# Attention kernel: 64-row score matmuls, 1024-column maxima, two score banks, values issued in pairs of steps

## Chip, cores and metric

One core of one Trainium2 chip. The metric is device microseconds (us) of one execution; a run's time and the span of its profile are given where they are used.

## What is computed

A small vision tower for 8 images. Each image is embedded into 1024 tokens of width 128 (a 29-wide feature times a matrix, plus a position code), and a class token stands ahead of them. Two layers of softmax attention with 8 heads of width 16 follow, then a mixture of 64 experts, two of which each token goes to. Only the attention is touched by the change:

```
scores = einsum('bshc,bthc->bhst', q, k) * factor
attn   = softmax(scores, axis=-1)
ctx    = einsum('bhst,bthc->bshc', attn, v)
```

All of it is kept near fp32 precision: queries and keys are split into a high and a low part that TensorE multiplies in its rounded fp32 format, and the values are multiplied in fp32.

## The kernel before

**Slots, heads, steps.** The 16 attentions (8 images, 2 layers) are run one after another as 16 slots. A slot has 8 heads of 8 steps, 64 steps in all, numbered t; step c of head h handles one block of 128 tokens against all 1024. In each step TensorE does three things, in the order written out in `pe_slot` (L598 to L632):

- `maxima` (L447): two matmuls of 512 columns with the queries as weights. VectorE takes the largest score of each row out of them (L885 to L888), one reduction of 512 columns per matmul. This runs three heads ahead of the scores, since the row maxima must be known before the exponentials (they go through a transpose, `turn_maxima`, and a DMA into a spare row of the stacked queries).
- `scores` (L462): two matmuls of 512 columns, now with the keys as weights, so that the scores come out transposed and with the maxima already taken off. ScalarE turns each into exponentials in the tile `pr` (L816).
- `values` (L473): four fp32 matmuls of 256 columns with 32-column weights, side by side in four column strips of the array, for the step before. They wait for that step's exponentials. An fp32 matmul shows as two instructions, so a step has 8 of them.

The two matmuls of a kind alternate with the other kind: maxima, score, maxima, score, values.

**Operands.** Two heads share a 128-row tile `qst`: the even head lies in rows 0 to 63, the odd one in rows 64 to 127. The keys have a tile `kst` for each head with the other half zero, so that every matmul runs over 128 rows and the zeros take the other head out.

**Banks.** TensorE's results lie in eight banks of 512 fp32 columns. Three hold scores, in turn, three hold maxima, one (`psV`) the running values of a head, and one (`psX`) everything else. A matmul into a bank waits until the engine that reads it has freed it: maxima on VectorE (semaphore `p1u`), scores on ScalarE (`exp`).

**The other work.** The next slot's preparation (projections, norms), the last slot's finish and the routing to experts are spread over the steps by a table of due steps (`STEP`, L50). At a due step, TensorE does its part behind the values (I call this a turn), in `psX`; ScalarE or VectorE takes it out in the same step of its own order (VectorE one step later), and the next turn waits for that (semaphore `xfree`). Examples: `q0`, `q1`, `k0`, `k1` at steps 28, 29, 31, 32 (L514), `o0`, `o1` at 6 and 7 (L569), `tv` at step 3 of each head for the head before (L487, L488), `tm` at step 1 of each head (L460). VectorE's order in a step (`dve_slot`, L1085) is: the first reduction of maxima, the other work due, the second reduction. ScalarE's (`act_slot`, L806) is: the two exponentials, then the other work due.

After the 16 slots come the routing of the last image and the experts (from about 2283 us), which the change does not touch.

Of the kernel before, what the change touches and what calls it, by code (L numbers as in the profile page):

```python
# [7 lines left out]
ALU = mybir.AluOpType  # L8
ACT = mybir.ActivationFunctionType
AX_X = mybir.AxisListType.X  # L10
F32 = mybir.dt.float32
F32R = mybir.dt.float32r
# [4 lines left out]
P = 128  # L17
D = 128
H = 8
C = D // H  # L20
B = 8
S = 1024
NC = S // P
# [13 lines left out]
def later(n):  # L37

    return not (isinstance(n, int) and n == 0)

OUT_OF_BOUNDS = float(1 << 20)
HALF = 64
# [80 lines left out]
def build(nc, x, cls_tok, pe, tokW, wq1, wk1, wv1, bq1, bk1, bv1, wo1, bo1,  # L123
# [3 lines left out]
    with ctx:  # L127
        def sb(name, shape, dt=F32):
            return ctx.enter_context(nc.sbuf_tensor(name, shape, dt))
# [55 lines left out]
        qst = sb("qst", [P, H // 2, S], F32R)  # L185
        kst = sb("kst", [P, H, S], F32R)
        zrow = sb("zrow", [NC, P])
# [4 lines left out]
        bdp = sb("bdp", [P, 2, 2, H], F32R)  # L192
        mxu = sb("mxu", [P, 2, H, NC, 3])
        mr = sb("mr", [P, H, NC], F32R)
        mT = sb("mT", [NC, 2, P], F32R)
        pck = sb("pck", [P, H, NC])
        pr = sb("pr", [P, 4, S])
# [72 lines left out]

        def bank_free(u):

            before = u - 3 if u >= 3 else max(v for v in range(UNITS) if v % 3 == u) - UNITS
            return before + 1


# [25 lines left out]
        def _(sp):  # L302
# [15 lines left out]
            for h in range(H):  # L318

                p0 = HALF * (h % 2) + GRP  # L320
                sp.dma_start(kst[p0:p0 + 1, h, :].bitcast(F32), mT[:, 0, :].bitcast(F32)).then_inc(s["minus"], 16)

# [4 lines left out]
            def stack(p, z=None):  # L327

                for p0 in (GRP, HALF + GRP):
                    sp.dma_start(qst[p0:p0 + 1, p, :].bitcast(F32), zrow[:, :]).then_inc(s["stk%d" % p], 16)  # L330
                if z is not None:
                    sp.wait_ge(s["xfree"], z.turn("k1") + 1)
                for h in (2 * p, 2 * p + 1):
                    for src, dst, parts in ((qh, qst[:, p, :], (0, 1)), (ql, qst[:, p, :], (2,)),
                                            (kh, kst[:, h, :], (0, 2)), (kl, kst[:, h, :], (1,))):
                        for r in parts:
                            p0 = HALF * (h % 2) + C * r
                            sp.dma_start(dst[p0:p0 + C, :].bitcast(F32),
                                         src[C * h:C * h + C, :].bitcast(F32)).then_inc(s["stk%d" % p], 16)
# [97 lines left out]
        def _(pe_):  # L437
# [9 lines left out]
            def maxima(n, h, c, i):  # L447

                if h % 2 == 0 and c == 0 and i == 0:
                    pe_.wait_ge(s["stk%d" % (h // 2)], STK * (n + 1))  # L450
                u = U_HEAD * h + 2 * c + i
                if u >= 3 or later(n):
                    pe_.wait_ge(s["p1u"], UNITS * n + (TAKEN_0 + bank_free(u)))
                pe_.matmul(ps[:, 3 + u % 3, :], qst[:, h // 2, c * P:(c + 1) * P], kst[:, h, 512 * i:512 * i + 512],  # L454
                           start=True, stop=True).then_inc(s["p1"], 1)

# [5 lines left out]
            def scores(n, h, c, i):  # L462

                u = U_HEAD * h + 2 * c + i
                if c == 0 and i == 0 and h % 2 == 0:
                    for r in range(2):
                        pe_.wait_ge(s["mrow%d" % r], 16 * (n * (H // 2) + h // 2 + 1))
                if u >= 3 or later(n):
                    pe_.wait_ge(s["exp"], UNITS * n + bank_free(u))
                pe_.matmul(ps[:, u % 3, :], kst[:, h, c * P:(c + 1) * P],  # L470
                           qst[:, h // 2, 512 * i:512 * i + 512], start=True, stop=True).then_inc(s["p2"], 1)

# [125 lines left out]
            def pe_slot(z):  # L598
                n = z.n
                w = z.k % 2  # L600
                for h in range(H):
                    for c in range(NC):
                        t = NC * h + c
                        for i in range(2):
# [4 lines left out]
                            scores(n, h, c, i)  # L609
                        if c >= 1:  # L610
                            values(n, w, h, c - 1)
                        elif h >= 1:
                            values(n, w, h - 1, NC - 1)
                        elif z.prev:
                            values(z.n - 1, 1 - w, H - 1, NC - 1)
                        if c == 1 and h + 2 < H:
# [28 lines left out]
            z = Outside(2 * B)  # L645
            values(z.n - 1, 1, H - 1, NC - 1)
            turn_values(z, z.n - 1, H - 1, "tv7")
# [55 lines left out]
        def _(act):  # L703
# [102 lines left out]
            def act_slot(z):  # L806
                n = z.n
                for h in range(H):
                    for c in range(NC):
                        t = NC * h + c  # L810

                        for i in range(2):
                            act.wait_ge(s["p2"], UNITS * n + 2 * t + i + 1)
                            if i == 0 and (t >= 4 or z.prev):
                                act.wait_ge(s["av"], n * T_ATT + t - 3)
                            act.activation(pr[:, t % 4, 512 * i:512 * i + 512], ps[:, (2 * t + i) % 3, :], ACT.Exp,  # L816
                                           scale=SCALE).then_inc(s["exp"], 1)
# [47 lines left out]
        def _(dve):  # L865
# [18 lines left out]

            def maxima(n, w, h, c, i):  # L885
                u = U_HEAD * h + 2 * c + i
                dve.wait_ge(s["p1"], UNITS * n + u + 1)
                dve.tensor_reduce(mxu[:, w, h, c, i:i + 1], ps[:, 3 + u % 3, :], AX_X, ALU.max).then_inc(s["p1u"], 1)  # L888

            def row_maxima(n, w, h):  # L890
                dve.wait_ge(s["p1u"], UNITS * n + (TAKEN_0 + U_HEAD * (h + 1)))
                dve.tensor_reduce(mr[:, h, :], mxu[:, w, h, :, :], AX_X, ALU.max).then_inc(s["mr"], 1)

            def class_key(n, w, h):

                dve.wait_ge(s["mr"], n * H + h + 1)
                dve.tensor_tensor(pck[:, h, :], mxu[:, w, h, :, 2], mr[:, h, :].bitcast(F32),
                                  ALU.subtract).then_inc(s["pd"], 1)
# [30 lines left out]
            def prepare(z, name, link):  # L929
# [50 lines left out]
                elif name == "ck":  # L980
                    dve.tensor_reduce(mxu[:, w, :, :, 2], psX[:, 0:2 * NC * H].rearrange(
                        "p (c i h) -> p h c i", i=2, h=H), AX_X, ALU.add).then_inc(s["xfree"], 1)
# [102 lines left out]
            def dve_slot(z):  # L1085
# [4 lines left out]
                for h in range(H):  # L1090
                    for c in range(NC):
# [3 lines left out]
                        if h + 3 < H:  # L1095
                            maxima(n, w, h + 3, c, 0)
                        elif z.nxt:
                            maxima(z.n + 1, 1 - w, h + 3 - H, c, 0)
                        if c == 0 and h + 2 < H:
# [25 lines left out]
                        if z.prev and z.k in (3, 0):  # L1125
                            for name in DVE_ROUTE:
                                if t == STEP[name]:
                                    route(z, name, rlink)
                        if h + 3 < H:
                            maxima(n, w, h + 3, c, 1)  # L1130
                        elif z.nxt:
                            maxima(z.n + 1, 1 - w, h + 3 - H, c, 1)

# [4 lines left out]
            for h in range(3):  # L1138
                for c in range(NC):
                    for i in range(2):  # L1140
                        maxima(0, 0, h, c, i)
                if h < 2:
                    row_maxima(0, 0, h)
                    class_key(0, 0, h)
# [315 lines left out]
```

## Time and profile before

| | |
|---|---|
| median of 3 runs | 2952.05 us (2951.22 to 2953.53) |
| profiled execution, span from first to last instruction | 2951.3 us |
| granted TensorE clock, mean of the span | 0.945 |
| opening, up to the first score | 113 us |
| slots 0 to 14 | 1967.5 us |
| last slot | 109 us |
| routing of the last image, experts, output | 761 us |

The page lists no other time of the profiled execution than its span, which lies 0.75 us under the median of the runs. Engines are called PE (TensorE), PEld (its weight loads), DVE (VectorE), ACT (ScalarE), POOL (GpSimd). In the chain of waits a piece runs from the end of what came before to its own end. In the timeline a matmul is drawn from its start, and its end is modelled.

### The profile page before, as it was taken

What the parts mean: (1) busy time and instruction counts of PE and PEld (TensorE: products, weight loads), DVE (VectorE), ACT (ScalarE), POOL (GpSimd) and SP (SyncE); (2) the same over time, 40 slices, a digit from 0 to 9 for tenths busy, and PEclk for the clock granted to TensorE, in tenths of its full rate; (3) what the DMA queues carried; (4) which work ended last, traced back from release to release, by engine and by line L of the source; (5) the groups of instructions that cost most, each with busy time, mean ns of one, the idle gap of its engine ahead of it and who ended that gap; (6) DMA issues with size and microseconds to landing.
All of it is one profiled execution on the core that took longest, in us unless ns stands there. A gap on an engine that the chain in (4) does not pass through costs nothing.

```text
span 2951.3 us, 59587 instructions
## 1 busy us (share of the span) xinstructions
PE 2546.8 (86%) x17992; PEld 1561.3 (53%) x17992; DVE 1908.3 (65%) x4529; ACT 1615.6 (55%) x3289; POOL 733.3 (25%) x1090
## 2 busy tenths in 40 slices
PE   3889999999999999999999999999971999999100
PEld 2445555555555555555555555555531999999100
DVE  2767777787878778777878878777832444444122
ACT  1356776666677666667776666776650444444000
POOL 2152010333401032431103143100234111111666
PEclk9999999999999999999999999999985999999555
DMA  1363102121120212111121212111001454555343
GB/s 35 64 165 80 34 13 45 23 50 31 34 34 13 36 23 50 32 34 24 24 35 22 39 33 41 24 23 34 21 6 46 145 161 151 156 154 159 93 91 72
DMA packets 142013, 173.47 MB, mean 59 GB/s; under 512 B 27831, under 2 KB 101058, under 8 KB 141744
## 3 DMA queue, kind: packets, MB, share of 16 engines
q1 hardware_dynamic: 122288, 122.76, 18.8%
q0 software_dynamic: 19456, 47.37, 5.9%
q8 instruction: 138, 2.26, 0.3%
q14 instruction: 131, 1.07, 0.1%
HBM read 71.26 MB, written 51.91 MB: 42 GB/s over the span
## 4 chain that ended last, share of the span: by engine, by line
PE 68%; issue 12%; POOL 7%; DVE 6%; ACT 5%; DMA 1%; SPq 1%; DVEq 0%; ACTq 0%; POOLq 0%
PE ps L454 15%; PE psV L480 14%; PE ps L470 12%; PE ps L682 8%; PE ps L672 3%; PE psX L514 2%; PE ps L673 2%; PE ps L674 2%; ACT pr L816 2%; POOL slots_in L1328 2%; DVE mxu L888 2%; ACT N L713 1%; POOL G L1395 1%; PE psX L528 1%; POOL N L1395 1%
## 5 line engine op out<-in xcount | busy, mean ns | idle before, releaser
L888 DVE TENSOR_REDUCE mxu<-ps 128x1 f32<-128x512 f32 x2048 | 1350.2, 683 | 437.5 <-PE ps L454 430.2
L816 ACT ACTIVATE pr<-ps 128x512 f32<-128x512 f32 x2048 | 1109.1, 594 | 496.1 <-PE ps L470 493.4
L454 PE MATMUL ps<-kst,qst 128*128 128x512 f32 x2048 | 931.8, 459 | 11.1 <-DMA kst<-kl 5.9
L470 PE MATMUL ps<-qst,kst 128*128 128x512 f32 x2048 | 810.9, 398 | 7.8 <-DMA qst<-mT 6.9
L480 PE MATMUL psV<-pr,vt 128*32 128x256 f32 x8192 | 656.9, 392 | 3.1 <-ACT avs L725 2.7
L454 PEld LDWEIGHTS ps<-kst,qst 128*128 128x128 f32 x2048 | 393.9, 193 | 245.8 <-DVE mxu L888 168.0
L470 PEld LDWEIGHTS ps<-qst,kst 128*128 128x128 f32 x2048 | 388.4, 191 | 76.8 <-issue 15.6
L480 PEld LDWEIGHTS psV<-pr,vt 128*32 128x32 f32 x8192 | 162.5, 108 | 377.1 <-issue 349.8
L1300 POOL TENSOR_TENSOR Ut<-vcb,pck 128x128 f32<-128x128 f32 x128 | 50.7, 405 | 930.0 <-ACT pck L709 918.1
L682 PE MATMUL ps<-ctxT,pr 128*128 128x128 f32 x2048 | 238.9, 275 | 0.0
L682 PEld LDWEIGHTS ps<-ctxT,pr 128*128 128x128 f32 x2048 | 236.1, 192 | 1.4
L1189 DVE TENSOR_TENSOR hb<-ps,x 128x512 f32<-128x512 f32 x64 | 44.2, 691 | 260.8 <-PE ps L682 260.8
L860 ACT ACT_TABLE_LOAD x32 | 41.1, 1283 | 291.1 <-PE ps L674 291.1
L860 ACT ACTIVATE pr<-ps,b1t 128x512 f32<-128x512 f32 x256 | 153.3, 697 | 0.4
L1328 POOL DMA_INDIRECT slots_in<-x,sidx x144 | 140.7, 977 | 45.9 <-issue 45.9
L1379 POOL DMA_DIRECT2D slots_out<-hb x64 | 48.2, 753 | 417.0 <-DVE hb L1189 398.3
L672 PE MATMUL ps<-kh,qh 128*128 128x512 f32 x256 | 116.1, 454 | 1.4
L673 PE MATMUL ps<-kh,ql 128*128 128x512 f32 x256 | 102.4, 400 | 0.0
L674 PE MATMUL ps<-kl,qh 128*128 128x512 f32 x256 | 102.0, 399 | 0.0
L1249 POOL TENSOR_TENSOR sm<-st 128x9 f32<-128x9 f32 x32 | 6.8, 212 | 327.4 <-DVE st L925 326.1
L672 PEld LDWEIGHTS ps<-kh,qh 128*128 128x128 f32 x256 | 79.7, 311 | 11.4 <-ACT pr L860 10.9
L673 PEld LDWEIGHTS ps<-kh,ql 128*128 128x128 f32 x256 | 81.0, 316 | 0.1
(222 smaller groups left out, 2580.9 us busy)
## 6 DMA issues: line engine op xcount, KB each, us to landing
qst<-qh SPq DMA_DIRECT2D x256, 64.0 KB
kst<-kh SPq DMA_DIRECT2D x256, 64.0 KB
slots_in<-G POOLq DMA_DIRECT2D x64, 256.0 KB, 5.0
N<-slots_in SPq DMA_DIRECT2D x64, 256.0 KB, 4.3
nT<-in_w SPq DMA_DIRECT2D x64, 256.0 KB, 4.5
ctxT<-in_w SPq DMA_DIRECT2D x64, 256.0 KB, 2.6
slots_out<-hb POOLq DMA_DIRECT2D x64, 256.0 KB, 3.9
qst<-ql SPq DMA_DIRECT2D x128, 64.0 KB
```

Of the source, the lines that this page charges most:

```text
L454: pe_.matmul(ps[:, 3 + u % 3, :], qst[:, h // 2, c * P:(c + 1) * P], kst[:, h, 512 * i:512 * i + 512], start=True, stop=True).then_inc(s[" ...
L470: pe_.matmul(ps[:, u % 3, :], kst[:, h, c * P:(c + 1) * P], qst[:, h // 2, 512 * i:512 * i + 512], start=True, stop=True).then_inc(s["p2"], 1)
L480: mm = pe_.matmul(psV[32 * j:32 * j + 32, 0:256], vt[:, w, c, h, :], pr[:, t % 4, 256 * j:256 * j + 256], start=(c == 0), stop=(c == NC - 1))
L514: mm = pe_.matmul(psX[:, :], (wq if name[0] == "q" else wk)[:, a, :], nT[:, 1 + 4 * i:5 + 4 * i, :].rearrange("p c s -> p (c s)"), start=T ...
L672: pe_.matmul(ps[:, f, :], w1h[i][:, f:F:FC], xh[i], start=True, stop=False)
L673: pe_.matmul(ps[:, f, :], w1l[i][:, f:F:FC], xh[i], start=False, stop=False)
L674: pe_.matmul(ps[:, f, :], w1h[i][:, f:F:FC], xl[i], start=False, stop=True).then_inc(s["hp"], 1)
L682: mm = pe_.matmul(ps[:, 4 + i, c * P:(c + 1) * P], hid[i][:, f, c * P:(c + 1) * P], w2t[i][:, f, :], start=(f == 0), stop=(f == FC - 1))
L816: act.activation(pr[:, t % 4, 512 * i:512 * i + 512], ps[:, (2 * t + i) % 3, :], ACT.Exp, scale=SCALE).then_inc(s["exp"], 1)
L860: act.activation(hid[i][:, f, :], ps[:, f, :], ACT.Gelu_apprx_tanh, bias=b1t[:, f, bass.ds(e, 1)]).then_inc(s["gl"], 1)
L888: dve.tensor_reduce(mxu[:, w, h, c, i:i + 1], ps[:, 3 + u % 3, :], AX_X, ALU.max).then_inc(s["p1u"], 1)
L1328: pool.indirect_dma_start(out=slots_in, out_offset=bass.IndirectOffsetOnAxis(ap=sidx[:, c, k:k + 1], axis=0), in_=x2[:, c, :], in_offset=N ...
```

## The change

Queries and keys of a head are now multiplied over that head's 64 rows alone, so two heads share a `kst` tile. A maxima tile is 1024 columns (two banks) with one reduction and one semaphore step; two such tiles take four banks. Two banks are left for scores in place of three. The values of two steps are issued at every even step, behind the scores, and none at odd steps. VectorE's order in a step loses the second reduction at its end.

```diff
-        kst = sb("kst", [P, H, S], F32R)
+        kst = sb("kst", [P, H // 2, S], F32R)
...
-        mxu = sb("mxu", [P, 2, H, NC, 3])
+        mxu = sb("mxu", [P, 2, H, NC, 2])
...
             # maxima, on PE
-                u = U_HEAD * h + 2 * c + i
-                if u >= 3 or later(n):
-                    pe_.wait_ge(s["p1u"], UNITS * n + (TAKEN_0 + bank_free(u)))
-                pe_.matmul(ps[:, 3 + u % 3, :], qst[:, h // 2, c * P:(c + 1) * P], kst[:, h, 512 * i:512 * i + 512],
-                           start=True, stop=True).then_inc(s["p1"], 1)
+                m = NC * h + c
+                if i == 0 and (m >= 2 or later(n)):
+                    pe_.wait_ge(s["p1u"], T_ATT * n + (TAKEN_0 + m - 1))
+                half = slice(HALF * (h % 2), HALF * (h % 2) + HALF)
+                mm = pe_.matmul(ps[:, 2 * (m % 2) + i, :], qst[half, h // 2, c * P:(c + 1) * P],
+                                kst[half, h // 2, 512 * i:512 * i + 512], start=True, stop=True)
+                if i == 1:
+                    mm.then_inc(s["p1"], 1)
...
             # scores, on PE
-                if u >= 3 or later(n):
-                    pe_.wait_ge(s["exp"], UNITS * n + bank_free(u))
-                pe_.matmul(ps[:, u % 3, :], kst[:, h, c * P:(c + 1) * P],
-                           qst[:, h // 2, 512 * i:512 * i + 512], start=True, stop=True).then_inc(s["p2"], 1)
+                if u >= 2 or later(n):
+                    pe_.wait_ge(s["exp"], UNITS * n + u - 1)
+                half = slice(HALF * (h % 2), HALF * (h % 2) + HALF)
+                pe_.matmul(ps[:, 4 + u % 2, :], kst[half, h // 2, c * P:(c + 1) * P],
+                           qst[half, h // 2, 512 * i:512 * i + 512], start=True, stop=True).then_inc(s["p2"], 1)
...
             # pe_slot
-                        if c >= 1:
-                            values(n, w, h, c - 1)
-                        elif h >= 1:
-                            values(n, w, h - 1, NC - 1)
-                        elif z.prev:
-                            values(z.n - 1, 1 - w, H - 1, NC - 1)
+                        for back in (2, 1) if c % 2 == 0 else ():
+                            if c >= 2:
+                                values(n, w, h, c - back)
+                            elif h >= 1:
+                                values(n, w, h - 1, NC - back)
+                            elif z.prev:
+                                values(z.n - 1, 1 - w, H - 1, NC - back)
...
             # maxima, on DVE
-                dve.tensor_reduce(mxu[:, w, h, c, i:i + 1], ps[:, 3 + u % 3, :], AX_X, ALU.max).then_inc(s["p1u"], 1)
+                dve.tensor_reduce(mxu[:, w, h, c, 0:1], ps[:, 2 * (m % 2):2 * (m % 2) + 2, :].rearrange(
+                    "p b s -> p (b s)"), AX_X, ALU.max).then_inc(s["p1u"], 1)
...
             # dve_slot: the call at the end of a step goes, the one at its start covers both halves
-                            maxima(n, w, h + 3, c, 0)
+                            maxima(n, w, h + 3, c)
...
-                        if h + 3 < H:
-                            maxima(n, w, h + 3, c, 1)
-                        elif z.nxt:
-                            maxima(z.n + 1, 1 - w, h + 3 - H, c, 1)
```

The DMAs that fill `kst` keep their number and their place in SP's order. The clearing of `kst` on POOL at the start covers half as much. ScalarE's exponentials read banks 4 and 5 in turn, and its waits are unchanged.

## Rows read from the trace of the kernel before

**Rows 1.** The page, part 1: busy time, share of the span, instructions.

```profile
PE 2546.8 (86%) x17992; PEld 1561.3 (53%) x17992; DVE 1908.3 (65%) x4529; ACT 1615.6 (55%) x3289; POOL 733.3 (25%) x1090
```

**Rows 2.** Windows: slots 0 to 14, slot 2 alone; then clock, DMA share, GB/s.

```profile
113.40:2080.90 1967.50, 1911.36 (x13877) 1022.57 (x13876) 1539.06 (x3675) 1325.07 (x2802) 446.41 (x749) 0.99 0.20 38
```

```profile
382.70:509.30 126.60, 124.57 (x903) 65.81 (x902) 98.67 (x223) 88.84 (x188) 10.84 (x32) 1.00 0.16 28
```

**Rows 3.** Groups by line and form: busy us, mean ns | idle before, releasers.

```profile
L888 DVE TENSOR_REDUCE mxu<-ps 128x1 f32<-128x512 f32 x2048 | 1350.2, 683 | 437.5 <-PE ps L454 430.2
L816 ACT ACTIVATE pr<-ps 128x512 f32<-128x512 f32 x2048 | 1109.1, 594 | 496.1 <-PE ps L470 493.4 <-issue 0.5
...
L761 ACT ACTIVATE qh<-psX,bq 128x512 fp32r<-128x512 f32 x16 | 11.0, 689 | 20.4 <-PE psX L514 20.4
...
L1047 DVE TENSOR_REDUCE pk<-oh 128x18 f32<-128x1152 f32 x8 | 10.8, 1345 | 20.0 <-POOL oh L1318 20.0
...
L981 DVE TENSOR_REDUCE mxu<-psX 128x64 f32<-128x128 f32 x16 | 4.6, 285 | 3.7 <-PE psX L524 3.7
...
L986 DVE COPY pcT<-psX 128x64 f32<-128x64 f32 x16 | 2.9, 180 | 4.5 <-PE psX L543 4.5
```

**Rows 4.** Chain of waits, a step of slot 6 without a turn: start, us, what.

```profile
1018.82 0.43 PE ps L454
1019.25 0.23 PE ps L470
...
1019.94 0.57 PE psV L480 x8
```

**Rows 5.** Chain: values followed by another matmul group of 32-column weights.

```profile
1028.73 0.57 PE psV L480 x8
1029.30 0.44 PE psX L547 x16
```

**Rows 6.** Timeline, start of a step: a matmul from a standing start; two exponentials.

```profile
1000.16 0.50 PE L454 MATMUL ps<-kst,qst 128*128 128x512 f32 x1
...
1001.02 1.08 ACT L816 ACTIVATE pr<-ps 128x512 f32<-128x512 f32 x2 [0.62 <-PE ps L470]
```

**Rows 7.** Chain, steps 6 to 7 of slot 3: o0 ends at 523.65, then o1.

```profile
523.65 0.24 PE ps L454
...
524.53 0.69 DVE G L1013
...
525.26 1.16 PE psX L569 x8
```

**Rows 8.** Chain, steps 2 to 3 of slot 3: tv7 taken out, then ct0.

```profile
515.38 0.28 DVE U L905
...
516.46 0.63 PE psX L563 x4
```

**Rows 9.** Chain, steps 31 to 32 of slot 3: k0 taken out, then k1.

```profile
575.15 0.75 DVE kl L978
...
575.95 1.12 PE psX L514 x2
```

**Rows 10.** Chain, a tv turn of slot 6, right behind the values.

```profile
1010.71 0.26 PE psX L487
1010.97 0.11 PE psX L488
```

**Rows 11.** Chain, step 14 of slot 3: a turn over 29 rows, then maxima over 128.

```profile
538.31 1.08 PE psX L500 x8
539.39 0.44 PE ps L454
```

**Rows 12.** Chain, experts: 32 matmuls of 128 columns, weights loaded for each.

```profile
2290.87 3.57 PE ps L682 x32
```

**Rows 13.** Windows around a stall at the end of slot 4; then clock, DMA share, GB/s.

```profile
777.30:780.70 3.40, 1.65 (x12) 0.83 (x12) 1.75 (x5) 0.70 (x2) 2.49 (x4) 1.00 0.51 101
780.70:784.10 3.40, 3.40 (x19) 1.55 (x14) 1.71 (x4) 1.91 (x4) 2.68 (x3) 0.50 0.71 134
```

More of the change, by code:

```diff
@@ L269, in build @@
         TAKEN_0 = 1024
-        def bank_free(u):
-            before = u - 3 if u >= 3 else max(v for v in range(UNITS) if v % 3 == u) - UNITS
-            return before + 1
         def slots(eng, slot):
@@ L320, in _ @@
                 p0 = HALF * (h % 2) + GRP
-                sp.dma_start(kst[p0:p0 + 1, h, :].bitcast(F32), mT[:, 0, :].bitcast(F32)).then_inc(s["minus"], 16)
+                sp.dma_start(kst[p0:p0 + 1, h // 2, :].bitcast(F32), mT[:, 0, :].bitcast(F32)).then_inc(s["minus"], 16)
             def load_tokens(b):
@@ L334, in stack @@
                     for src, dst, parts in ((qh, qst[:, p, :], (0, 1)), (ql, qst[:, p, :], (2,)),
-                                            (kh, kst[:, h, :], (0, 2)), (kl, kst[:, h, :], (1,))):
+                                            (kh, kst[:, p, :], (0, 2)), (kl, kst[:, p, :], (1,))):
                         for r in parts:
@@ L645, in _ @@
             z = Outside(2 * B)
-            values(z.n - 1, 1, H - 1, NC - 1)
+            for back in (2, 1):
+                values(z.n - 1, 1, H - 1, NC - back)
             turn_values(z, z.n - 1, H - 1, "tv7")
@@ L815, in act_slot @@
                                 act.wait_ge(s["av"], n * T_ATT + t - 3)
-                            act.activation(pr[:, t % 4, 512 * i:512 * i + 512], ps[:, (2 * t + i) % 3, :], ACT.Exp,
+                            act.activation(pr[:, t % 4, 512 * i:512 * i + 512], ps[:, 4 + i, :], ACT.Exp,
                                            scale=SCALE).then_inc(s["exp"], 1)
@@ L883, in _, with maxima @@
             dve.wait_ge(s["cls"], 16)
-            def maxima(n, w, h, c, i):
-                u = U_HEAD * h + 2 * c + i
-                dve.wait_ge(s["p1"], UNITS * n + u + 1)
-                dve.tensor_reduce(mxu[:, w, h, c, i:i + 1], ps[:, 3 + u % 3, :], AX_X, ALU.max).then_inc(s["p1u"], 1)
+            def maxima(n, w, h, c):
+                m = NC * h + c
+                dve.wait_ge(s["p1"], T_ATT * n + m + 1)
+                dve.tensor_reduce(mxu[:, w, h, c, 0:1], ps[:, 2 * (m % 2):2 * (m % 2) + 2, :].rearrange(
+                    "p b s -> p (b s)"), AX_X, ALU.max).then_inc(s["p1u"], 1)
             def row_maxima(n, w, h):
-                dve.wait_ge(s["p1u"], UNITS * n + (TAKEN_0 + U_HEAD * (h + 1)))
+                dve.wait_ge(s["p1u"], T_ATT * n + (TAKEN_0 + NC * (h + 1)))
                 dve.tensor_reduce(mr[:, h, :], mxu[:, w, h, :, :], AX_X, ALU.max).then_inc(s["mr"], 1)
@@ L896, in class_key @@
                 dve.wait_ge(s["mr"], n * H + h + 1)
-                dve.tensor_tensor(pck[:, h, :], mxu[:, w, h, :, 2], mr[:, h, :].bitcast(F32),
+                dve.tensor_tensor(pck[:, h, :], mxu[:, w, h, :, 1], mr[:, h, :].bitcast(F32),
                                   ALU.subtract).then_inc(s["pd"], 1)
@@ L980, in prepare @@
                 elif name == "ck":
-                    dve.tensor_reduce(mxu[:, w, :, :, 2], psX[:, 0:2 * NC * H].rearrange(
+                    dve.tensor_reduce(mxu[:, w, :, :, 1], psX[:, 0:2 * NC * H].rearrange(
                         "p (c i h) -> p h c i", i=2, h=H), AX_X, ALU.add).then_inc(s["xfree"], 1)
@@ L1095, in dve_slot @@
                         if h + 3 < H:
-                            maxima(n, w, h + 3, c, 0)
+                            maxima(n, w, h + 3, c)
                         elif z.nxt:
-                            maxima(z.n + 1, 1 - w, h + 3 - H, c, 0)
+                            maxima(z.n + 1, 1 - w, h + 3 - H, c)
                         if c == 0 and h + 2 < H:
@@ L1139, in _ @@
                 for c in range(NC):
-                    for i in range(2):
-                        maxima(0, 0, h, c, i)
+                    maxima(0, 0, h, c)
                 if h < 2:
```

## Prediction

> **What bounds the kernel now.** I read the busy shares first [rows 1], then the windows by stage and for one slot [rows 2], then the chain of waits through single steps, since the shares are near each other. In slot 2 PE is busy 124.6 of 126.6 us, DVE 98.7 and ACT 88.8: PE sets the pace and the others wait for it [rows 2, 3]. The chain says what a step costs: maxima 0.43, three matmuls of 0.23, values 0.57, in all 1.69 us [rows 4]. So 64 steps take 108 us of the slot's 126.6; the other 18 are turns. Two things are hidden in the 0.43 and the 0.57. A matmul right behind the values ends 0.20 later than one behind its like. And the values take 0.57 behind scores, while a group of the same 32-column shape behind values takes 0.44, for as much array work [rows 5]. The chain also leaves PE already: between o0 and o1 it runs from the maxima through the reduction to DVE's taking out of `psX`, and only then to the next turn [rows 7]; at tv7 and ct0, and at k0 and k1, it does so too [rows 8, 9].
>
> **The change part by part.** I follow two steps, an even one and the odd one behind it, from T, the end of the second exponential of the step before.
>
> *The loop with two score banks.* The even step's second score may start only when that exponential has freed its bank. From T: 0.04 to hand over (DVE ends at 525.22, PE's o1 starts at 525.26 [rows 7]), 0.50 for a matmul from a standing start [rows 6]. Behind it stand 16 value instructions: 0.57 and 0.44, that is 1.01 [rows 4, 5]. Then the odd step's first maxima, 0.43. Its first score uses the other 64 rows of the array and can run beside the maxima; no row shows that. Column strips do run side by side (8 value instructions in 0.57). Bounds: level with the maxima (0.00) and one behind the other (0.23). I take 0.11, because PE takes one weight load and matmul per 0.11 [rows 12], and the weights have to be loaded one after the other. Then 0.04 and the two exponentials of the odd step, 1.08 [rows 6]; their end is the next T. The sum is 0.54 + 1.01 + 0.54 + 1.12 = 3.21 us, where two steps take 3.38 now. Gain: 0.17 a pair, **5.4 us a slot** (32 pairs). PE's work has shrunk far more, but ACT and PE now wait for each other once per pair. DVE is not the limit: the 1024-column reduction I put at 0.683 + 512 x 1.03 ns = 1.21 us (the slope from the 512 and the 1152 column reductions [rows 3]), 2.4 in 3.21.
>
> The Trainium skill, "TensorE: Matmul & The Clock Gate", Part 3, has matmuls of different row groups start about 4 ns apart; by that the pair would be 3.10 and the whole about 56 us less than I forecast (an estimate from that page). No run here shows row groups side by side yet.
>
> *Odd turns.* At an odd step PE is through its four matmuls 0.77 after the values or even turn end (call that V), and the exponentials hold the next even step's second score until V + 2.20 (0.54 + 1.12 + 0.54). Of an odd turn 2.20 - 0.77 - 0.77 = 0.66 us is therefore free. That hides the seven tv turns, which cost 0.37 - 0.20 = 0.17 each now [rows 10], and parts of oc, k0, vc, cq1 and cf (an estimate, 1.6 together): **2.8 less a slot**.
>
> *Handovers through `psX`.* Where an even turn's result is taken out by DVE and an odd turn follows, the cover goes. Today PE has the odd step's four matmuls and its values to do, 1.50 us, while DVE does one reduction of 512 columns and then the taking out. After the change PE arrives at V + 0.77. DVE gets both halves of the maxima at V + 0.66, reduces for 1.21, takes out for w, hands over (0.08 in all), and the turn takes X; then 0.77 to the even score. That is V + 2.72 + w + X against 2.20: a delay of 0.52 + w + X. The same count for the kernel of now gives w - 0.49 + X - 0.19 (for o1: 0.69 and 1.16, so 1.17). So each handover with w over 0.49 costs 1.20 us more: tv7 to ct0 (w 1.04 [rows 8]), o0 to o1 (0.69 [rows 7]), q0 to q1 and k1 to tm (0.75 [rows 9]). The short ones, ck to cc (0.29) and pt to co (0.18) [rows 3], cost 1.0 and 0.9. Six together: **6.7 more a slot**. What is queued behind the waiting turn on PE is the next maxima and scores, so ACT and DVE both run dry.
>
> *Odd turn, then even turn.* By the same count DVE gives `psX` back 2.3 us after tv (reduction, then 0.37 for L905 and L907), and PE is through its values 1.87 after it: 0.45, at steps 28, 36, 52, 60: **1.8 more**. From k0 to k1 the wait grows from 0.26 to 0.92: **0.7 more**.
>
> *Changing the shape.* A turn over another number of rows costs 0.20 on the way back: behind e0, over 29 rows, maxima take 0.44, behind o0 0.24 [rows 11, 7]. Now every even turn (14 a slot) is followed by maxima over 64 rows: **2.8 more**, bounds 0 and 2.8 (the nearest row is at the upper end, I take it).
>
> *ACT's own part.* Seven even turns are taken out by ACT in 0.6 to 0.7 us [rows 3], where the odd step's first exponential is due after 0.58: some 0.15 each, **1.0 more**.
>
> *Without effect.* SP's queue keeps its DMAs and their order; the smaller clear on POOL ends earlier, but the tokens land later than it does; the row maxima read 16 in place of 24 columns. The opening's 48 reductions of 0.68 become 24 of 1.21: about 3 us less, once. The last slot's heads 5 to 7 have no maxima and take 2.46 a pair now (1.69 - 0.46 twice); the loop gives 0.54 + 1.01 + 0.43 + 1.12 = 3.10, over 12 pairs 7.7, of which I count 5 (its end hangs on DVE and POOL); with its other heads +3.5.
>
> **Sum.** Per slot -5.4 - 2.8 + 6.7 + 1.8 + 0.7 + 2.8 + 1.0 = +4.8 us. For the 15 first slots +72, the last +3.5, the opening -3: +73 on the profiled 2951.3, or 3024. The median of the runs lies 0.75 above that span, so 3025. Bounds: the score's lag from 0.00 to 0.23 is -56 to +61 us over 512 pairs, the shape term -42 to 0; my own errors in w and X perhaps 30. So this case reaches from 2945 to 3095. About 0.2% (6 us) is what a measurement of this kernel can tell from no change.
>
> **Rivals.**
> 1. *The handovers cost no more than now* (faster). Place: DVE's return of `psX` at odd steps. If it comes by V + 1.5 in place of V + 2.7, the 6.7 + 1.8 + 0.7 fall away: -4.4 a slot, 2951 - 67 = 2885, and 2840 if changing the shape is free as well. For it: DVE and ACT have idle time, and a DVE that has run ahead would return sooner. Against: the order on DVE puts the reduction first, and it can't start before both halves are there; even now the chain runs through it [rows 7 to 9]. Chance 0.24.
> 2. *The packing pays in full.* If PE stayed the bound and maxima and scores cost half, 0.46 of 1.69 us would go in every step, some 470 us: 2480. Against it is the loop of two banks. Chance 0.02. Beside this stands the Trainium skill, "TensorEngine Tiling (Array Packing)", Overview, which gives up to 2 times for a contraction of 64 rows or fewer.
> 3. *The row halves don't run side by side*, so the change does not do what it says. Then the score ends 0.23 behind, the pair is 3.33, PE is through an odd step only 1.12 after V, and of the odd turns nearly nothing is hidden (about 7 us a slot that I count as gone or saved come back); handovers cost 0.4 more each. That is +17 to +18 a slot: 3220. Chance 0.12.
> 4. *The clock falls.* At the end of slot 4 a stretch in which PE was busy 1.65 of 3.40 us was followed by one at 0.50 of the clock, 1.2 GHz [rows 13]. A handover leaves PE idle some 1.9 us. A stretch at half the clock costs up to 1.7 us; three in four of the 96 handovers would be 122 more: 3147. For it: PE would stand idle often where it hardly does now. Against: the steps around a handover keep it busy. Chance 0.14.
>
> **How the numbers follow.** The forecast has 0.48. Faster by over 0.2%: rivals 1 and 2 and the low end of the forecast, 0.28. Within 0.2%: 0.05, from the forecast's low end. Slower: 0.67. The range must hold 8 in 10: from 2840, the lower end of rival 1, to 3150, which takes in rival 4; rivals 2 and 3 stay outside, with a little of the others. The likeliest case alone: 2945 to 3095.
>
> **What would show it.** The loop: two steps without a turn at 3.2 us, and in the chain ACT's exponentials between the odd scores and the even step's second score. The values: 16 in about 1.0. The score beside the maxima: it ends 0.1 behind, not 0.23. The handovers: PE idle about 2 us ahead of o1, q1, ct0, tm at step 33, cc and co, each ended by DVE, with a 1024-column reduction of 1.2 us ahead of it in the chain. Shape: maxima behind o0 at 0.43. Wrong would be: pairs well under 3.1 us, no idle time ahead of those turns, PE above 90% busy, or a clock under 0.9 in the slots.

## The result, and the profile after

The changed kernel takes 3208.4 us (median of 4 runs, 3198.0 to 3218.8) against 2952.8 us for the kernel before on the same chip: a ratio of 1.087 (95% interval 1.084 to 1.089), slower by 256 us. The forecast was 3025 with a range up to 3150. The direction was right, the size was not.

The page after, part 1 (busy time, share of the span, instructions), answers [rows 1]:

```profile
PE 2506.3 (78%) x17992; PEld 1425.8 (45%) x17992; DVE 1831.0 (57%) x3505; ACT 1616.9 (51%) x3289; POOL 728.6 (23%) x1090
```

Every share has fallen; no engine is busy more than 78% of the time. The windows for slots 0 to 14 (us, then busy time of PE, PEld, DVE, ACT, POOL; then clock, DMA share, GB/s) answer [rows 2]:

```profile
116.20:2328.10 2211.90, 1876.26 (x13870) 893.36 (x13870) 1465.03 (x2715) 1325.19 (x2801) 445.33 (x749) 0.88 0.18 34
```

So the slots took 244 us longer (1967.5 before), and nearly all of the loss is there; the opening took 3 us more (the sum had 3 less; why is open) and the last slot 4 us more, as the sum had it. PE stands idle for 336 us of it (2211.9 less 1876.3), where it was 56 before. And the clock is 0.88, where it was 0.99: by the clock's own records 537 us of the slots ran at the lower level, 1.2 GHz, against 27 before.

The page's groups (busy us, mean ns, idle before with its releaser) answer [rows 3]:

```profile
L889 DVE TENSOR_REDUCE mxu<-ps 128x1 f32<-128x1024 f32 x1024 | 1238.4, 1219 | 760.5 <-PE ps L450 753.5
L817 ACT ACTIVATE pr<-ps 128x512 f32<-128x512 f32 x2048 | 1108.2, 593 | 561.8 <-PE ps L469 546.7
```

The wide reduction takes the 1.21 us that I had worked out. DVE and ACT wait more for PE than before (760 against 438 us, 562 against 496), and PE waits for them: a ring in which each runs dry.

**The loop without turns.** The timeline, steps 54 to 56 of slot 6 (start, us, engine, line; in brackets the idle time before):

```profile
1134.07 1.07 PE L479 MATMUL psV<-pr,vt 128*32 128x256 f32 x16
...
1135.06 0.18 PEld L450 LDWEIGHTS ps<-kst,qst 64*128 64x128 f32 x1 [0.41 <-issue]
1135.07 0.50 PE L450 MATMUL ps<-kst,qst 64*128 64x512 f32 x1
1135.07 0.18 PEld L469 LDWEIGHTS ps<-qst,kst 64*128 64x128 f32 x1
1135.07 0.50 PE L469 MATMUL ps<-qst,kst 64*128 64x512 f32 x1
...
1135.69 1.09 ACT L817 ACTIVATE pr<-ps 128x512 f32<-128x512 f32 x2 [0.58 <-PE ps L469]
...
1136.82 0.49 PE L469 MATMUL ps<-qst,kst 64*128 64x512 f32 x1
```

Maxima and score start at the same time (1135.07) and take 0.50 each: the row halves do run side by side, with no lag, and their weight loads start 0.01 us apart. The even step's second score (1136.82) comes when the odd step's exponentials end (1135.69 + 1.09). This is the ring of the forecast, only tighter. Counted as the forecast counts it, from one even step's second score to the next, the pairs of steps without a turn (12, 20, 44, 54) take 2.99 to 3.19 us at the full clock, median 3.10, in the eight slots without routing (1, 2, 5, 6, 9, 10, 13, 14). The forecast was 3.21, and the kernel before takes 3.38 to 3.41. From first score to first score, which is how all pairs are counted below, the least of the eight is 2.85 to 2.96, against 3.38 to 3.39 before.

**A handover.** The chain of waits from q0 to q1 in slot 7 (start, us, what), to be read beside [rows 9], which has k0 to k1 before:

```profile
1217.91 0.43 PE ps L450
1218.34 0.01 PE ps L469
1218.34 0.24 PE ps L450
...
1218.61 0.06 DVE mxu L889
...
1219.75 0.20 DVE den L914
1219.94 0.63 DVE ql L980
...
1220.62 1.12 PE psX L513 x2
```

The timeline's line of q1:

```profile
1220.62 1.12 PE L513 MATMUL psX<-nT,wq 128*128 128x512 f32 x2 [2.04 <-DVE ql L980]
```

q0 is followed by maxima over 64 rows at 0.43. The reduction can't start before both halves are there (1218.61). Only after it come DVE's other pieces of the step, a reciprocal and then the taking out of `psX`, and then q1. PE is idle for 2.04 us ahead of q1.

**A wait that I had not foreseen.** The timeline, slot 7, steps 20 to 23:

```profile
1198.99 1.21 DVE L889 TENSOR_REDUCE mxu<-ps 128x1 f32<-128x1024 f32 x1
...
1200.12 0.67 DVE L927 BATCH_NORM_STATS2 st<-hb 128x6 f32<-128x128 f32 x3
...
1200.87 0.21 POOL L1246 TENSOR_TENSOR sm<-st 128x9 f32<-128x9 f32 x1 [9.12 <-DVE st L927]
...
1202.80 1.80 POOL L1259 TENSOR_TENSOR sm<-sm,consts 128x9 f32<-128x9 f32 x1
...
1205.20 1.26 ACT L714 ACTIVATE N<-hb,sm 128x128 f32<-128x128 f32 x3 [1.41 <-POOL sm L1262]
1206.37 1.05 ACT L817 ACTIVATE pr<-ps 128x512 f32<-128x512 f32 x2
1206.99 0.18 PEld L469 LDWEIGHTS ps<-qst,kst 64*128 64x128 f32 x1 [2.24 <-ACT pr L817]
1206.99 0.50 PE L469 MATMUL ps<-qst,kst 64*128 64x512 f32 x1 [1.92 <-ACT pr L817]
```

The third piece of a norm's statistics (L927) stands behind the wide reduction on DVE. It releases a chain of small operations on POOL, one of 1.80 us among them. ACT's part of the norm (`norm1a`, due at step 22) waits for that chain, the exponentials stand behind it on ACT, and PE waits 1.92 us for the exponentials. The norm due at step 13, which only the eight slots without routing have, does the same. The groups of ACT's norm pieces in the slots, after:

```profile
L714 ACT ACTIVATE G<-hb,sm 128x128 f32<-128x128 f32 x72 | 30.2, 487 | 12.2 <-POOL sm L1262 12.2
L714 ACT ACTIVATE N<-G,sm 128x128 f32<-128x128 f32 x72 | 30.1, 482 | 8.3 <-POOL sm L1262 8.3
L714 ACT ACTIVATE N<-hb,sm 128x128 f32<-128x128 f32 x63 | 26.3, 482 | 10.0 <-POOL sm L1262 10.0
```

and the costliest of the same three before, the others at 0.0:

```profile
L713 ACT ACTIVATE G<-hb,sm 128x128 f32<-128x128 f32 x72 | 30.3, 487 | 0.5 <-POOL sm L1265 0.4
```

**The clock.** Windows around the handovers from k0 to k1 and from k1 to tm, then the stretch behind them:

```profile
1226.70:1230.10 3.40, 2.36 (x22) 0.73 (x10) 1.66 (x3) 1.61 (x4) 0.00 (x0) 1.00 0.00 0
1230.10:1233.50 3.40, 1.28 (x15) 0.62 (x17) 2.17 (x4) 1.75 (x5) 0.00 (x0) 1.00 0.03 4
1233.50:1236.90 3.40, 3.40 (x23) 1.28 (x15) 1.43 (x2) 1.74 (x5) 0.00 (x0) 0.50 0.47 78
```

PE was busy 1.28 of 3.40 us while it waited for `psX`, and the next stretch was granted 0.50. It is the picture of [rows 13], which was one place in the kernel before; here the clock falls 80 times in the slots (4 times before). The Trainium skill, "TensorE: Matmul & The Clock Gate", in its section "A second HAM failure mode", says that short idle times between groups of matmuls can make the clock swing between its levels; this trace agrees (80 falls, 537 us).

### The profile page after: what moved, and what is told of

It reads as the page before. It is cut to its first block, busy times and chain, and to the rows that moved or that the text cites. A ratio compares the mean times of both kernels' runs of the same rounds, so it can differ in the third digit from the quotient of the medians.

```text
span 3201.0 us, 57021 instructions
## 1 busy us (share of the span) xinstructions
PE 2506.3 (78%) x17992; PEld 1425.8 (45%) x17992; DVE 1831.0 (57%) x3505; ACT 1616.9 (51%) x3289; POOL 728.6 (23%) x1090
## 4 chain that ended last, share of the span: by engine, by line
issue 38%; PE 34%; POOL 14%; DVE 8%; ACT 2%; SPq 2%; DMA 1%; POOLq 0%; DVEq 0%; ACTq 0%
PE ps L683 7%; PE ps L450 7%; PE psV L479 5%; POOL slots_in L1325 4%; DVE mxu L889 3%; PE ps L673 2%; PE ps L469 2%; PE ps L674 2%; PE ps L675 2%; POOL sm L1259 2%; PE psX L513 2%; POOL G L1392 1%; POOL N L1392 1%; SPq L333 1%; ACT pr L817 1%
## 5 line engine op out<-in xcount | busy, mean ns | idle before, releaser
L889 DVE TENSOR_REDUCE mxu<-ps 128x1 f32<-128x1024 f32 x1024 | 1238.4, 1219 | 760.5 <-PE ps L450 753.5
L469 PE MATMUL ps<-qst,kst 64*128 64x512 f32 x2048 | 912.4, 507 | 68.4 <-ACT pr L817 56.9
L450 PE MATMUL ps<-kst,qst 64*128 64x512 f32 x2048 | 856.6, 499 | 21.0 <-DVE mxu L889 14.7
L479 PE MATMUL psV<-pr,vt 128*32 128x256 f32 x8192 | 635.5, 434 | 0.4 <-ACT pr L817 0.4
L450 PEld LDWEIGHTS ps<-kst,qst 64*128 64x128 f32 x2048 | 361.4, 209 | 327.5 <-issue 193.3
L469 PEld LDWEIGHTS ps<-qst,kst 64*128 64x128 f32 x2048 | 368.5, 205 | 211.2 <-ACT pr L817 187.5
L479 PEld LDWEIGHTS psV<-pr,vt 128*32 128x32 f32 x8192 | 231.8, 119 | 286.1 <-issue 196.7
```

The costliest lines, as they stand in the source:

```text
L450: mm = pe_.matmul(ps[:, 2 * (m % 2) + i, :], qst[half, h // 2, c * P:(c + 1) * P], kst[half, h // 2, 512 * i:512 * i + 512], start=True, s ...
L469: pe_.matmul(ps[:, 4 + u % 2, :], kst[half, h // 2, c * P:(c + 1) * P], qst[half, h // 2, 512 * i:512 * i + 512], start=True, stop=True).t ...
L479: mm = pe_.matmul(psV[32 * j:32 * j + 32, 0:256], vt[:, w, c, h, :], pr[:, t % 4, 256 * j:256 * j + 256], start=(c == 0), stop=(c == NC - 1))
L889: dve.tensor_reduce(mxu[:, w, h, c, 0:1], ps[:, 2 * (m % 2):2 * (m % 2) + 2, :].rearrange("p b s -> p (b s)"), AX_X, ALU.max).then_inc(s[" ...
```

## The experiments

The expectations speak of four theories. **W**: the loss comes from waits around DVE's order, with the wide reduction ahead of all else in a step, and the low clock follows from those waits. **C**: the loss is the clock, which falls because PE's work has become thin. **L**: it is the ring of the two score banks. **P**: it is the pairing of the values. All ratios are to the kernel before on the same chip (2951 to 2953 us); since it differs so little from chip to chip, the times of runs are also set against each other. Two numbers from each trace stand beside them: the time at the lower clock in the slots, and the "clean slot", the sum over the 32 pairs of steps of the least time in the eight slots without routing, which leaves most of the low clock out. Before they are 27 us and 126.0; after, 537 us and 134.7. In after a few pairs (4, 16, 34 and 40 above all) are at the low clock in all eight slots, so 12.8 us of low clock are left in the 134.7; before, e2 and e4 have none in theirs.

### e1: the due work first

After, with the reduction moved behind DVE's other work of the step. It is the one edit to the changed kernel.

```diff
             # dve_slot, at the start of a step
-                        if h + 3 < H:
-                            maxima(n, w, h + 3, c)
-                        elif z.nxt:
-                            maxima(z.n + 1, 1 - w, h + 3 - H, c)
                         if c == 0 and h + 2 < H:
                             row_maxima(n, w, h + 2)
...
                                     route(z, name, rlink)
+                        if h + 3 < H:
+                            maxima(n, w, h + 3, c)
+                        elif z.nxt:
+                            maxima(z.n + 1, 1 - w, h + 3 - H, c)
```

> The changed kernel with one edit: in a step, VectorE does the other work due first and the 1024-column reduction last. Theory W (the time went into waits: a handover of psX stands behind a 1.2 us reduction, and PE idles there until the clock falls): each handover gets about 1.2 us shorter, some 8 to 9 us a slot at full clock, and the time at half clock in the slots falls from 537 us to under 300; 2,960 to 3,050 us. Rival C (the clock is low because of the 64-row matmuls or the thinner PE work as such): half-clock time stays over 450 us, time over 3,070. Rival L (the loop of two score banks alone is what costs): less than 2% off, over 3,140.

Measured: 2843.95 us, ratio 0.963 (0.961 to 0.965). 364 us less than after, from the order alone. Clean slot 116.9, low clock 150 us. The timeline of q0 to q1 in e1:

```profile
1046.50 0.69 ACT L762 ACTIVATE qh<-psX,bq 128x512 fp32r<-128x512 f32 x1 [1.59 <-PE psX L513]
...
1047.22 0.75 DVE L980 SCALAR_TENSOR_TENSOR ql<-psX,bq,qh 128x512 fp32r<-128x512 f32 x1 [1.75 <-ACT qh L762]
1047.88 1.21 DVE L889 TENSOR_REDUCE mxu<-ps 128x1 f32<-128x1024 f32 x1
...
1048.02 1.12 PE L513 MATMUL psX<-nT,wq 128*128 128x512 f32 x2 [1.11 <-DVE ql L980]
```

DVE takes `psX` out first and reduces after; PE is idle 1.11 in place of 2.04 us, and what DVE now waits for is ACT. The norms' wait is gone too:

```profile
L714 ACT ACTIVATE G<-hb,sm 128x128 f32<-128x128 f32 x72 | 30.2, 493 | 0.3 <-POOL sm L1262 0.3
L714 ACT ACTIVATE N<-G,sm 128x128 f32<-128x128 f32 x72 | 30.1, 486 | 0.0
L714 ACT ACTIVATE N<-hb,sm 128x128 f32<-128x128 f32 x63 | 26.3, 486 | 0.0
```

30.5 us of ACT's idle time ahead of them have become 0.3. W's direction holds, but the gain is over 100 us more than W had: both waits, and most of the low clock, hang on the one order. Step 14 keeps a part: its pair takes 4.23 us at the least, where it was 3.39 before and 5.80 after. C and L fall as the main cause, since e1 keeps the 64 rows and the two banks and beats the kernel before.

### e2: idle matmuls where PE waits

After, with 28 small bf16 matmuls at seven steps with a stall, into an unused half of `psV`. Nobody reads them.

```diff
+FILL = (3, 7, 15, 29, 31, 39, 61)
...
+                        if t in FILL:
+                            for r in range(28):
+                                pe_.matmul(psV[:, 256:256 + P], lower[:, :], ones_bf[:, :], start=False, stop=False)
```

> The changed kernel with 28 idle matmuls (128 columns, bf16, into the unused half of the bank of the values; about 1.6 us at full clock) ahead of the turns at steps 3, 7, 15, 29, 31, 39 and 61, where PE waits for psX. The output stays the reference's. Theory W: the waits keep their length, the work fits into them, and the clock falls less: half-clock time from 537 us to under 300, time 3,090 to 3,160. Rival C (64-row matmuls or thin work as such lower the clock): half-clock time within 20% of 537 and no time gained. If the fill does not fit into the waits: slower, up to 3,300.

Measured: 3129.68 us, ratio 1.060 (1.058 to 1.062), as W had it. Its slots:

```profile
115.40:2253.00 2137.60, 1925.97 (x16808) 1015.63 (x16808) 1462.24 (x2715) 1324.28 (x2801) 445.35 (x749) 0.95 0.18 36
```

The low clock went from 537 to 201 us and the slots from 2211.9 to 2137.6. So 336 us of it were worth 74 us, **0.22 us for each**. That is net of what the filling costs (in the eight slots the pair at step 14 grew from 5.9 to 7.2 us and that at 30 from 4.0 to 4.9, on average), so it is a price at the least. The kernel is still 178 us slower than before, but with 201 us of low clock and the filling's cost in it, so e2 doesn't show which is the larger part, the clock or the waits.

### e3: 64 rows alone

Before, with the score and maxima matmuls over 64 rows; three score banks, narrow reductions and single values stay.

```diff
+                half = slice(HALF * (h % 2), HALF * (h % 2) + HALF)
-                ... qst[:, h // 2, c * P:(c + 1) * P], kst[:, h, 512 * i:512 * i + 512],
+                ... qst[half, h // 2, c * P:(c + 1) * P], kst[half, h // 2, 512 * i:512 * i + 512],
```

> The kernel before with the 64-row matmuls alone (shared key tiles; six banks, 512-column reductions and values in every step as before). Theory W: row halves run side by side, a step's PE work falls from 1.69 to about 1.25 us, VectorE becomes the bound at about 1.6 us a step, no step waits in a loop: 2,620 to 2,750 us, clock in the slots over 0.95. Rival C (64-row matmuls bring the clock down): clock in the slots under 0.9, time over 2,850.

Measured: 2858.89 us, ratio 0.968 (0.967 to 0.970). A gain of 3.2%, but less than W's. Its slots:

```profile
113.40:1993.10 1879.70, 1701.60 (x13877) 732.38 (x13876) 1531.51 (x3676) 1324.45 (x2801) 447.13 (x749) 0.95 0.21 40
```

Pairs without a turn fall from 3.38 to 2.46 us at step 44, but DVE is now busy 1532 of 1880 us; and the low clock grew from 27 to 171 us. So C has a part of the truth: thinner work on PE brings some low clock by itself, though not 537 us.

### e4: the changed kernel over 128 rows

After, with a `kst` tile for each head again and every score matmul over 128 rows.

```diff
-                ... qst[half, h // 2, c * P:(c + 1) * P], kst[half, h // 2, 512 * i:512 * i + 512], ...
+                ... qst[:, h // 2, c * P:(c + 1) * P], kst[:, h, 512 * i:512 * i + 512], ...
```

> The changed kernel with matmuls over 128 rows again (a key tile for each head, the rest of the change kept). Theory W: the score ends 0.23 us behind the maxima, each odd step is 0.35 to 0.45 us longer, the waits stay; PE is busier, so the clock falls somewhat less: 3,180 to 3,350 us. Rival C: the clock in the slots comes back over 0.95 and the time is under 3,100.

Measured: 3176.12 us, ratio 1.077 (1.075 to 1.079), 4 us under W's range and faster than after. The clean slot is 135.5, 0.8 over after, so the waits do not need the 64 rows. How much the 64 rows save among them can't be read from that 0.8, since after has low clock in its least times; e2, which has 64 rows and none, is at 131.8. The low clock is 174 us in place of 537, with more for PE to do. What the 64 rows save between these waits is less than what they lose by the clock.

### e5, e6 and e7: pairing

e5 is before with the values in pairs, e6 is e3 with them, e7 is after with the values back in every step.

```diff
-                        if c >= 1:
-                            values(n, w, h, c - 1)
...
+                        for back in (2, 1) if c % 2 == 0 else ():
+                            if c >= 2:
+                                values(n, w, h, c - back)
```

> The kernel before with the values of two steps issued together at even steps, and nothing else (128 rows, six banks, 512-column reductions). Theory W: a pair of steps loses one change of shape, 3.38 to about 3.05 us; an odd turn behind a handover waits some 0.4 us more; clock unchanged: 2,800 to 2,870 us. Rival P (issuing the values in pairs is what starves ScalarE and costs the time): slower than before, over 2,960.

> The kernel before with the 64-row matmuls and the paired values, keeping three score banks and the 512-column reductions. Theory W: VectorE is the bound as with the 64 rows alone (2,859 us), so pairing gives little: 2,800 to 2,870 us, clock somewhat lower than there. Rival P: over 2,900.

> The changed kernel with the values issued in every step again. Theory W: the loop through two score banks then takes about 2.8 us for two steps, PE has its values to do while VectorE holds psX, the clock falls less: 2,950 to 3,060 us. If pairing is a gain here as its saved change of shape says, it is slower than the changed kernel: over 3,230.

Measured: e5 2933.99 us, ratio 0.994 (0.992 to 0.996), much less than W had; e6 2882.98, 0.976 (0.975 to 0.978), just over; e7 3124.56, 1.058 (1.056 to 1.059), over 60 us more than W had. So pairing is worth 18 us where every matmul runs over 128 rows, costs 24 us where they run over 64 (e6 against e3), and costs 84 us in the changed kernel (after against e7). In e7 the low clock is still 427 us and ACT's norms still wait 30.6 us. P is a part of the loss, about a third of it, but not the main one.

### e8: two score banks alone

```diff
-                if u >= 3 or later(n):
-                    pe_.wait_ge(s["exp"], UNITS * n + bank_free(u))
-                pe_.matmul(ps[:, u % 3, :], kst[:, h, c * P:(c + 1) * P],
+                if u >= 2 or later(n):
+                    pe_.wait_ge(s["exp"], UNITS * n + u - 1)
+                pe_.matmul(ps[:, u % 2, :], kst[:, h, c * P:(c + 1) * P],
```

> The kernel before with two score banks in place of three, and nothing else. Theory W: PE needs 3.38 us for two steps and the loop through the banks 2.9, so it stays hidden: 2,945 to 2,975 us. Rival L (the two banks alone cost the time): over 3,000.

Measured, in 10 runs: 2955.8 us, ratio 1.001 (1.000 to 1.002). As W had it: no change while PE sets the pace. L falls, for the kernel in which every matmul runs over 128 rows.

### e9: narrow reductions in the changed kernel

After, with two 512-column reductions for each tile, the first ahead of DVE's other work and the second behind it, which is the order before.

```diff
-                            maxima(n, w, h + 3, c)
+                            maxima(n, w, h + 3, c, 0)
...
                                     route(z, name, rlink)
+                        if h + 3 < H:
+                            maxima(n, w, h + 3, c, 1)
```

> The changed kernel with 512-column reductions again, two to a tile of two banks, the first ahead of VectorE's other work and the second behind it, as in the kernel before (64 rows, two score banks and paired values kept). Theory W: what stands ahead of a handover is 0.75 us shorter (0.23 earlier start, 0.53 less reduction), some 5 to 6 us a slot with all handovers, and less time at half clock: 3,050 to 3,120 us. Rival V (it is not the wide reduction but only that PE has no values at odd steps): within 1% of the changed kernel, 3,175 or more.

Measured, in 10 runs: 2959.07 us (2936.4 to 2969.1), ratio 1.001 (0.999 to 1.004). 249 us less than after, about twice W's gain. The timeline of q0 to q1 in e9:

```profile
967.15 0.69 DVE L887 TENSOR_REDUCE mxu<-ps 128x1 f32<-128x512 f32 x1 [1.53 <-PE ps L450]
...
967.87 0.64 DVE L978 SCALAR_TENSOR_TENSOR ql<-psX,qh 128x512 fp32r<-128x512 f32 x1
968.43 0.68 DVE L887 TENSOR_REDUCE mxu<-ps 128x1 f32<-128x512 f32 x1
968.57 1.12 PE L511 MATMUL psX<-nT,wq 128*128 128x512 f32 x2 [1.21 <-DVE ql L978]
```

Only 0.69 us of reduction stand ahead of the taking out, and it begins as soon as the first half is there; PE's idle time is 1.21. ACT's norms wait 13.1 us in all in place of 30.5, and the low clock is 205 us. The norms and the clock came with the handovers. With e1, which keeps the reduction wide and only moves it, this shows the cause: it is the wide tile's reduction at the head of DVE's step that turned a design even with the kernel before into one 8.7% slower. What is left open is why e9 is 76 us slower than e6, which differs from it in the banks (three and three, not two and four): two score banks cost nothing while PE sets the pace (e8), and they were not tried alone with 64 rows.

### e10, e11 and e12: the norms, and the best of the parts

e10 is after with ACT's norm pieces due later. e11 is e1 with the same, e12 is e11 with the values in every step.

```diff
-    "stat0a": 7, "stat0b": 8, "stat0c": 9, "norm0a": 13, "norm0b": 14, "norm0c": 15,
+    "stat0a": 7, "stat0b": 8, "stat0c": 9, "norm0a": 15, "norm0b": 16, "norm0c": 17,
...
-    ... "norm1a": 22, "norm1b": 23, ...
+    ... "norm1a": 23, "norm1b": 23, ...
```

> The changed kernel with ScalarE's norm pieces due later (steps 13, 14, 15 to 15, 16, 17; step 22 to 23), where it blocked on POOL's result with exponentials queued behind. Theory W: the pairs at 14 (5.8 us, half of the slots) and 22 (4.4) come back to 3.0 to 3.5: some 2 to 3 us a slot, and less half clock: 3,130 to 3,175 us. Rival (the wait only moves to VectorE's statistics or PE's transposes): within 0.5% of 3,208.

> VectorE's work first and the late norms together. Theory W: 10 to 40 us under the 2,844 of work first alone. Rival: within 8 us of it, since with work first the pair at 14 lost only 1 us and that at 22 nothing.

> As the one before, with the values in every step. Theory W: without the waits the values are no cover any more; the loop through two banks takes 2.7 in place of 2.9 us for two steps, but PE pays the second change of shape where it is the bound: within 1.5% of the one with pairs, 2,780 to 2,860. If the pairing is what makes the changed design fast, it is over 2,880.

Measured: e10 3163.7 us, ratio 1.072 (1.070 to 1.074), 45 us less than after, within W's range. One of its norm groups, the other two being at 0.0 as well:

```profile
L714 ACT ACTIVATE G<-hb,sm 128x128 f32<-128x128 f32 x72 | 30.1, 489 | 0.0
```

The pairs at 14 and 22 fall by 2.7 and 1.3 us on average in the eight slots without routing, while that at 24 grows by 0.5; the clean slot goes from 134.7 to 130.2, and the low clock from 537 to 410 us. e11: 2859.09, 0.969 (0.966 to 0.971), 15 us slower than e1, a miss for W and for its rival. The likely reason is in e1's groups above: with the due work first ACT had no wait left to remove, and the pieces only moved. Pair 14 falls by 1.1 us on average, 16 and 24 grow by 0.95 and 1.15.

e12: **2788.84 us, ratio 0.945 (0.943 to 0.946)**, within W's range of 2,780 to 2,860 and the fastest of all; but it is 70 us (2.5%) under e11, where W had the two within 1.5%. So spreading the values is a gain even with the waits gone. Its slots:

```profile
116.20:1924.80 1808.60, 1710.93 (x13878) 776.86 (x13878) 1485.64 (x2715) 1318.22 (x2801) 446.46 (x749) 0.96 0.22 42
```

PE is busy 95% of them, and the clean slot is 111.5. The same 64 rows, wide tiles and two banks that cost 8.7% gain 5.5% once DVE does its due work first, the values are spread and the norm pieces come later (which was no help in e11; e12 without it was not run).

## Why the prediction was right and wrong

**Right: the handovers.** Terms of the working against the pairs after, at their least over the eight slots:

| pair of steps | before | terms | forecast | after |
|---|---|---|---|---|
| 2 (tv7 to ct0) | 4.44 | -0.17 +1.20 +0.20 | 5.67 | 5.81 |
| 6 (o0 to o1) | 5.36 | -0.17 +1.20 +0.20 | 6.59 | 6.87 |
| 28 (tv, q0 to q1) | 5.35 | -0.17 +1.20 +0.20 +0.45 | 7.03 | 7.03 |
| 32 (k0 to k1 to tm) | 4.78 | -0.17 +1.20 +0.20 +0.7 | 6.71 | 6.70 |
| 38 (ck to cc) | 5.19 | -0.17 +1.0 +0.20 | 6.22 | 6.35 |
| 60 (tv, pt to co) | 3.88 | -0.17 +0.9 +0.20 +0.45 | 5.26 | 5.34 |

All six are within 0.3 us. Rival 1 (handovers at no more than now) falls. The shape term was right (maxima behind q0 at 0.43), and so were the values (16 in 1.00 us in the chain).

**Off: the loop.** Score and maxima start together, not 0.11 apart, and pairs without a turn take 3.10 (median) in place of 3.21. That is the lower bound of the lag. The reason given for the 0.11, that the weights have to be loaded one after the other, holds in the trace before, where no two such loads for `ps` in a row start under 0.107 us apart, but not for two row halves, whose loads start 0.01 apart. The Trainium skill's 4 ns ("TensorE: Matmul & The Clock Gate", Part 3) was nearer than the value taken: the estimate worked out by it, 3.10, is the median measured. Rival 3 falls. Rival 2 does too: no pair without a turn is near half of 3.39.

**Wrong, first: the sum had no term for the clock.** I made the fall of the clock rival 4, with a chance of 0.14, as if it were another way for things to go. It is not: it comes with the forecast case, and it belonged in the sum. The argument against it ("the steps around a handover keep it busy") failed; they don't, as the 1.28 of 3.40 us above shows. That the waits bring most of the low clock is shown by taking them away: it goes from 537 us to 150 with DVE's due work first (e1), to 201 with seven waits filled (e2), to 410 with only the norms' waits gone (e10). The waits alone are not enough, though: with handovers as long and 128 rows it is 174 us (e4). It takes the waits and the thinner work between them, and the forecast itself had both. The price in rival 4, 122 us, came near by luck: it had 72 stretches of 3.4 us at half the clock and 1.7 us lost in each, where the slots had 537 us of low clock, at 0.22 us (e2) to 0.36 us (below) for each.

**Wrong, second: a term was missing.** The step costed DVE's delay only where DVE gives `psX` back. The same reduction delays every other piece of DVE's due work, among them the norms' statistics, and through POOL and ACT that reaches PE at steps 14 and 22. Neither pair had a term for it; they went from 3.39 and 3.40 to 5.80 and 4.40 at the least. By e10 the two fall by 1.5 us each on average over the 15 slots, which is 45 us (the norm of step 14 is there in eight of them), and some of that is the clock's.

**The account.** The slots took 244 us more. They had 510 us more of low clock. At e2's 0.22 these are worth 112 us, and that is the least, since e2 paid for its filling. Within the changed kernel, the same pair of steps costs about 0.36 us more per us at the low clock from slot to slot; by that they are worth 184. The rest, 132 to 60 us, are the waits at full clock. The clean slot fits this: it rose by 8.7 us, where I had 4.8 a slot, but 12.8 us of low clock are in it, and at 0.36 for each only 4.1 of the 8.7 are left. So the clock carries between about half and three quarters of the loss, and no run settles it better.

**What the range missed.** The forecast case and rival 4 could come together, and the range had them apart: 3025 + 122 = 3147 is about its upper end. With the norms' 45 on top it would have come to 3192. That the waits at full clock came out near the 73 us of the sum is luck in part, for two errors about cancel: the norms' 45 were missing, and the lag of 0.11 us in the loop, which isn't there, had put some 53 us too many into it (15 slots of 32 pairs).

**Signs.** PE idle for some 2 us ahead of q1, with a reduction of 1.2 us ahead of DVE's piece: as foretold. Of the signs of being wrong one came too, a clock under 0.9 in the slots (0.88). Pairs well under 3.1 us came only at the least (2.85), with the median at 3.10.

## What to carry to other kernels

When an instruction grows, look at what stands behind it on its own queue, all of it: here 0.54 us more of reduction at the head of each of DVE's steps, and its wait for the second half of the tile, cost 249 us (after against e9), and moving the whole of it to the tail turned the loss into a gain (e1). Follow each delayed piece through every engine to the one that sets the pace, with the pieces due at fixed steps first. And if a forecast puts repeated idle time on TensorE and thins its work as well, its clock belongs in the sum, not among the rivals.

## What was not expected of the hardware

- Two matmuls over different 64-row halves of the array start within 0.01 us of each other, and so do their weight loads, and they take no longer than one alone (0.50 us both).
- With 147 idle times of 1 us or more on PE in the slots, the lower clock was granted for 537 us, in 80 falls; before, with 4 such idle times, for 27 us. Filling idle time with unread matmuls made the kernel 2.4% faster (3208 to 3130).
- The number of long idle times does not tell the clock by itself: e4 has 126 of them and 174 us of low clock, e3 only 13 and 171 us.
- Doing less on PE brought lower clock too: from 27 to 171 us by halving the rows alone (e3), and from 174 to 537 us with the waits of the changed kernel (e4 against after).
